# Mixture-of-experts matmuls in plain float32 instead of three float32r passes, with alternating weight buffers

**Trace summary.** One profiled execution on the slowest core, in us unless ns is written; L12 is line 12 of the kernel. 1 busy time (PEld: TensorE's weight loads), 2 busy tenths in 40 slices (PEclk: granted clock), 3 DMA queues, 4 the chain that ended last, 5 costly groups with the idle time before them and its releaser, 6 DMA issues. The chain is left out here.

```text
span 2000.8 us, 27465 instructions
## 1 busy us (share of the span) xinstructions
PE 1561.5 (78%) x9804; PEld 894.5 (45%) x9804; DVE 1160.1 (58%) x1939; ACT 841.2 (42%) x1180; POOL 670.1 (33%) x592
## 2 busy tenths in 40 slices
PE   5888898887739999967889888887989874456644
PEld 3445545442738788854425343433425331122212
DVE  5666677662343543425565565657574624988883
ACT  2555555553113443322233242424334333767763
POOL 1111111120042131012163635444462652455543
PEclk8899999999559999998869898888989876777877
DMA  5001000000334454223001010101000004000000
GB/s 206 33 34 34 32 11 31 22 2 14 138 117 167 153 195 166 103 92 128 12 23 34 1 35 1 33 1 35 12 23 2 2 1 152 0 21 10 10 21 21
DMA packets 38289, 106.47 MB, mean 53 GB/s; under 512 B 4400, under 2 KB 14640, under 8 KB 34224
## 3 DMA queue, kind: packets, MB, share of 16 engines
q1 hardware_dynamic: 29696, 85.41, 11.8%
q0 software_dynamic: 5760, 18.88, 3.0%
q10 hardware_dynamic: 2736, 0.86, 0.2%
HBM read 81.28 MB, written 23.07 MB: 52 GB/s over the span
## 5 line engine op out<-in xcount | busy, mean ns | idle before, releaser
L425 POOL TENSOR_TENSOR w_probs<-w_probs,w_window 128x512 int32<-128x512 int32 (+1 forms) x216 | 246.1, 1166 | 101.5 <-ACT w_probs L628 100.9
L628 ACT ACTIVATE w_probs<-ps 128x512 f32<-128x512 f32 (+1 forms) x256 | 131.1, 543 | 231.8 <-PE ps L737 231.0
L522 DVE TENSOR_REDUCE w_neg_max<-ps 128x2 f32<-128x512 f32 x256 | 171.6, 685 | 97.9 <-PE ps L720 95.5
L522 DVE TENSOR_REDUCE c_neg_max<-ps 128x2 f32<-128x512 f32 x256 | 164.9, 682 | 15.2 <-PE ps L709 14.3
L628 ACT ACTIVATE c_probs<-ps 128x512 f32<-128x512 f32 x256 | 131.0, 619 | 46.2 <-PE ps L737 45.9
L716 PE MATMUL ps<-w_kT,w_qT 99*64 99x256 bf16 x1024 | 118.6, 316 | 26.6 <-DVE w_neg_max L522 25.1
L737 PE MATMUL ps<-w_qT,w_kT 102*128 102x512 bf16 (+1 forms) x256 | 98.4, 429 | 21.7 <-DVE w_neg_max L522 16.6
L709 PE MATMUL ps<-c_kT,c_qT 96*128 96x256 bf16 x512 | 99.0, 285 | 20.6 <-DVE c_neg_max L522 13.6
L720 PE MATMUL ps<-w_mask_q,identb 128*128 128x512 bf16 x256 | 113.3, 443 | 0.0
L1667 PE MATMUL ps<-f_w,f_xqT 128*128 128x512 bf16 x256 | 88.1, 521 | 30.3 <-DVE f_h L1542 21.3
L760 PE MATMUL ps<-w_probs,w_v_tok 128*32 128x256 f32 (+1 forms) x1024 | 79.1, 439 | 41.1 <-DVE w_probs L529 29.6
(11 more groups left out here) (298 smaller groups left out, 3720.4 us busy)
## 6 DMA issues: line engine op xcount, KB each, us to landing
m_wgu<-in_m_wgu SPq DMA_DIRECT2D x8, 1408.0 KB, 6.2
y_d<-m_y SPq DMA_DIRECT2D x8, 1280.0 KB, 6.4
c_w_raw<-in_f_w SPq DMA_DIRECT2D x8, 1024.0 KB, 4.7
m_w_raw<-in_f_w SPq DMA_DIRECT2D x8, 1024.0 KB, 6.2
m_wd<-in_m_wd SPq DMA_DIRECT2D x8, 768.0 KB, 6.9
c_ctxT<-in_ctxT SPq DMA_DIRECT2D x8, 512.0 KB, 3.4
m_rows_d<-m_xn SPq DMA_DIRECT2D x8, 512.0 KB, 5.8
w_d<-m_w_int SPq DMA_DIRECT2D x8, 512.0 KB, 3.6
```

What stands on the lines that cost most here:

```text
L425: nc.gpsimd.tensor_tensor(w, w, masks_of(0, qn), ALU.mult).then_inc(in_window, 1)
L522: nc.vector.tensor_reduce(neg_max[:, t, h:h + 2], bank(*j).rearrange("p (h k) -> p h k", h=2), AX.X, ALU.max, negate=True).then_inc(done[j ...
L628: nc.scalar.activation(weights(n), src, ACT.Exp).then_inc(done[jobs.slot(j)], 1)
```

**Timings so far.**

- median time of 3 runs: 1998.71 us (1995.96 to 2003.05)
- profiled execution: 2000.8 us span
- PE busy: 1561.5 us (78%)
- DVE busy: 1160.1 us (58%)
- ACT busy: 841.2 us (42%)
- DMA: 106.47 MB, mean 53 GB/s

**Reference program.**

```python
def _L0_ffn_ref(x, Wr, Wg, Wu, Wd):      # N = 2048 tokens, E = 8 experts, H = 512, I = 352
    xf = x.reshape(N, Hh)
    logits = jnp.einsum('nh,eh->ne', xf, Wr)
    gate = jax.nn.softmax(logits, axis=-1)
    top2_val, top2_idx = jax.lax.top_k(gate, 2)
    ...
    keep = rank <= cap                   # cap = 640 tokens an expert
    w_assign = jnp.where(keep, flat_val, 0.0)
    comb = jnp.zeros((N, E), x.dtype).at[tok, flat_idx].add(w_assign)
    g = jax.nn.silu(jnp.einsum('nh,eih->eni', xf, Wg))
    u = jnp.einsum('nh,eih->eni', xf, Wu)
    out_e = jnp.einsum('eni,ehi->enh', g * u, Wd)
    y = jnp.einsum('ne,enh->nh', comb, out_e)
...
x = x + jnp.tanh(g_ffn[0]) * _L0_ffn_ref(_layernorm(x, axis=-1), ...)
```

**Modification.** The expert matmuls take the float32 weights, rows and hidden values as they are, in one plain float32 matmul for each three of before. All splits into high and low parts are gone from VectorE and ScalarE. Both weight tensors have two buffers that alternate by expert: the first two experts' weights are requested at the start of the layer, and those of expert e + 2 once the gate and up matmuls (or the down matmuls) of expert e are done. Before its work on expert e, VectorE now waits for the gathered rows of e before it overwrites their slot list, and GpSimd waits for the transposes of e before it gathers e + 2. Beside what is shown, only semaphores are renamed.

```diff
@@ -836,10 +836,9 @@
     settle = sb("m_settle", [P, 1])
     mine = [sb(f"m_mine{i}", [P, CT], I32) for i in range(2)]
     xg = [sb(f"m_xg{i}", [P, CT, DM]) for i in range(2)]
-    xgT = [sb("m_xgT_" + n, [P, KT, CAP], F32R) for n in ("hi", "lo")]
-    wgu = sb("m_wgu", [P, KT, 2, FF])
-    wgu_parts = [sb("m_wgu_" + n, [P, KT, 2, FF], F32R) for n in ("hi", "lo")]
-    wd = sb("m_wd", [P, FT, DM])
+    xgT = sb("m_xgT", [P, KT, CAP])
+    wgu = [sb(f"m_wgu{i}", [P, KT, 2, FF]) for i in range(2)]
+    wd = [sb(f"m_wd{i}", [P, FT, DM]) for i in range(2)]
     w_mean = sb("m_w_mean", [P, 2])
     w_abs = sb("m_w_abs", [P, 2])
     w_inv = sb("m_w_inv", [P, 2])
@@ -854,10 +853,8 @@
         row_hot = sb("m_row_hot", [P, ASSIGN, P], BF16, where=router)
         col_hot = sb("m_col_hot", [P, ASSIGN, EXPERTS * CT], where=router)
         col_token = sb("m_col_token", [P, ASSIGN, 2, EXPERTS * CT], BF16, where=router)
-    wd_parts = [sb("m_wd_" + n, [P, FT, DM], F32R) for n in ("hi", "lo")]
     act_g = sb("m_act_g", [P, 2, CAP])
     hT = sb("m_hT", [P, FT, CAP])
-    hT_parts = [sb("m_hT_" + n, [P, FT, CAP], F32R) for n in ("hi", "lo")]
     y = sb("m_y", [P, CT, DM])
 
...
@@ -903,34 +899,27 @@
 
         return not isinstance(e, int) or e < EXPERTS
 
-    def passes(weights, data):
-
-        return (weights[0], data[1]), (weights[1], data[0]), (weights[0], data[0])
-
     with nc.Block() as block:
         @block.sync
         def _(sp):
             sp.dma_start(wr[:, :, :], io["m_wr"]).then_inc(loaded, 16)
             sp.dma_start(upper[:, :], io["m_upper"]).then_inc(loaded, 16)
 
-            def load_wgu(e, split=None):
-                src = io["m_wgu"][bass.ds(e, 1)].rearrange("o p k g f -> (o p) k g f")
-                if split is not None:
-
-                    sp.wait_ge(wgu_split, split)
-                sp.dma_start(wgu[:, :, :, :], src).then_inc(wgu_loaded, 16)
-
-            def load_wd(e, split=None):
-                src = io["m_wd"][bass.ds(e, 1)].rearrange("o p k n -> (o p) k n")
-                if split is not None:
-                    sp.wait_ge(wd_split, split)
-                sp.dma_start(wd[:, :, :], src).then_inc(wd_loaded, 16)
+            def load_wgu(e, par):
+                sp.dma_start(wgu[par][:, :, :, :], io["m_wgu"][bass.ds(e, 1)].rearrange("o p k g f -> (o p) k g f")
+                             ).then_inc(wgu_loaded, 16)
+
+            def load_wd(e, par):
+                sp.dma_start(wd[par][:, :, :], io["m_wd"][bass.ds(e, 1)].rearrange("o p k n -> (o p) k n")
+                             ).then_inc(wd_loaded, 16)
 
             def load_w(e):
                 sp.dma_start(w_raw[:, :], io["f_w"][bass.ds(e, 1)].rearrange("o p n -> (o p) n")).then_inc(w_loaded, 16)
 
-            load_wgu(0)
-            load_wd(0)
+            load_wgu(0, 0)
+            load_wd(0, 0)
+            load_wgu(1, 1)
+            load_wd(1, 1)
             load_w(0)
 
             def store(b, par):
@@ -942,21 +931,21 @@
             with sp.Fori(0, BATCH // QUAD) as quad:
                 for i in range(QUAD):
                     store(quad * QUAD + i, i)
-            load_wgu(1, split=4)
 
             def expert(e, par, pair):
-                if is_there(e + 1):
-                    load_wd(e + 1, split=e * 2 + 2)
-
                 sp.wait_ge(w_made, e + 1)
                 sp.dma_start(kept.w_d.rearrange("c p n -> (c p) n")[bass.ds(e * P, P), :], w_int[:, :]).then_inc(w_stored, 16)
                 if is_there(e + 1):
                     load_w(e + 1)
                 if is_there(e + 2):
-                    load_wgu(e + 2, split=e * 4 + 8)
+                    last = 2 * FT - 1
+                    sp.wait_ge(g_full[G.slot(last)], G.nth(e, last) + 1)
+                    load_wgu(e + 2, par)
 
                 sp.wait_ge(y_done, e * CT + CT)
                 sp.dma_start(kept.y_d[bass.ds(e * CAP, CAP), :].rearrange("(c p) d -> p c d", p=P), y[:, :, :]).then_inc(y_stored, 16)
+                if is_there(e + 2):
+                    load_wd(e + 2, par)
 
             expert_rounds(sp, expert)
             sp.wait_ge(y_stored, EXPERTS * 16)
@@ -991,6 +980,7 @@
 
             def expert(e, par, pair):
                 if is_there(e + 2):
+                    pool.wait_ge(xg_full, e * CT + CT)
                     gather(e + 2, par)
 
                 pool.wait_ge(w_stored, e * 16)
@@ -1121,34 +1111,10 @@
                 my_slots(e, e)
                 my_scale(e, e)
 
-            def split_wgu(e, k):
-
-                part = slice(k * KT // 2, k * KT // 2 + KT // 2)
-
-                dve.wait_ge(wgu_loaded, e * 16 + 16)
-                nc.vector.tensor_copy(wgu_parts[0][:, part, :, :], wgu[:, part, :, :]).then_inc(wgu_split, 1)
-                dve.wait_ge(wgu_split, e * 4 + 2 * k + 1)
-                nc.vector.tensor_tensor(wgu_parts[1][:, part, :, :], wgu[:, part, :, :], wgu_parts[0][:, part, :, :].bitcast(F32),
-                                        ALU.subtract).then_inc(wgu_split, 1)
-
-            def x_lo(e, c):
-                cols = slice(c * P, c * P + P)
-                dve.wait_ge(x_hi, e * CT + c + 1)
-                nc.vector.tensor_tensor(xgT[1][:, :, cols], x_bank, xgT[0][:, :, cols].bitcast(F32), ALU.subtract).then_inc(x_split, 1)
-
-            for k in range(2):
-                split_wgu(0, k)
-            for c in range(CT):
-                x_lo(0, c)
-
             def expert(e, par, pair):
                 if is_there(e + 2):
-
+                    dve.wait_ge(gathered[par], pair * (CT * 16) + CT * 16)
                     my_slots(e + 2, par)
-                dve.wait_ge(wd_split, e * 2 + 1)
-                nc.vector.tensor_tensor(wd_parts[1][:, :, :], wd[:, :, :], wd_parts[0][:, :, :].bitcast(F32),
-                                        ALU.subtract).then_inc(wd_split, 1)
-
                 dve.wait_ge(w_rounded, e + 1)
                 nc.vector.tensor_scalar(w_raw[:, :], w_raw[:, :], MAGIC - 1.0, MAGIC + 1.0, ALU.max, ALU.min
                                         ).then_inc(w_clipped, 1)
@@ -1165,22 +1131,8 @@
                                             act_g[0:rows, i % 2, :].rearrange("p (a n) -> p a n", a=2),
                                             ALU.mult).then_inc(g_done[G.slot(j)], 1)
 
-                def split(i):
-                    rows = FROWS[i]
-                    dve.wait_ge(h_hi, e * FT + i + 1)
-                    nc.vector.tensor_tensor(hT_parts[1][0:rows, i, :], hT[0:rows, i, :], hT_parts[0][0:rows, i, :].bitcast(F32),
-                                            ALU.subtract).then_inc(h_split, 1)
-
                 for i in range(FT):
                     product(i)
-                    if i:
-                        split(i - 1)
-                split(FT - 1)
-                if is_there(e + 1):
-                    for c in range(CT):
-                        x_lo(e + 1, c)
-                        if c < 2:
-                            split_wgu(e + 1, c)
 
             expert_rounds(dve, expert)
 
@@ -1204,16 +1156,12 @@
 
             def x_part(e, c):
                 act.wait_ge(xg_full, e * CT + c + 1)
-                nc.scalar.activation(xgT[0][:, :, c * P:c * P + P], x_bank, ACT.Copy).then_inc(x_hi, 1)
+                nc.scalar.activation(xgT[:, :, c * P:c * P + P], x_bank, ACT.Copy).then_inc(xg_done, 1)
 
             for c in range(CT):
                 x_part(0, c)
 
             def expert(e, par, pair):
-
-                act.wait_ge(wd_loaded, e * 16 + 16)
-                nc.scalar.activation(wd_parts[0][:, :, :], wd[:, :, :], ACT.Copy).then_inc(wd_split, 1)
-
                 act.wait_ge(w_loaded, e * 16 + 16)
 
                 act.wait_ge(mine_done, e + 2 if is_there(e + 1) else e + 1)
@@ -1228,17 +1176,8 @@
                     nc.scalar.activation(act_g[0:rows, i % 2, :].rearrange("p (a n) -> p a n", a=2), g_banks(j, rows),
                                          ACT.Silu).then_inc(g_done[G.slot(j)], 1)
 
-                def hidden_hi(i):
-                    j = 2 * i + 1
-                    rows = FROWS[i]
-                    act.wait_ge(g_done[G.slot(j)], G.nth(e, j) + 1)
-                    nc.scalar.activation(hT_parts[0][0:rows, i, :], hT[0:rows, i, :], ACT.Copy).then_inc(h_hi, 1)
-
                 for i in range(FT):
                     gate_of(i)
-                    if i:
-                        hidden_hi(i - 1)
-                hidden_hi(FT - 1)
 
                 act.wait_ge(y_stored, e * 16)
                 for c in range(CT):
@@ -1294,7 +1233,7 @@
 
             def transposes_of(e, c, par):
 
-                pe.wait_ge(x_split, e * CT + c)
+                pe.wait_ge(xg_done, e * CT + c)
                 for k in range(KT):
                     op = nc.tensor.transpose(x_bank[:, k, :], xg[par][:, c, k * P:k * P + P], ident[:, :])
                 op.then_inc(xg_full, 1)
@@ -1304,20 +1243,18 @@
                 transposes_of(0, c, 0)
 
             def expert(e, par, pair):
```

(27 more changed lines are left out.)

**Effect.** The kernel now needs 1.8% more time.

The changed kernel takes 2036.69 us (median of 4 runs, 2026.6 to 2048.47) against 1997.34 us for the kernel before in the same comparison. The ratio is 1.0182, 95% interval 1.0136 to 1.0228. The profiled execution spans 2035.0 us, that of before 2000.8 us.

The account below looks back on a forecast made before the run. TensorE was taken to bound the expert stage: an expert falls from some 37 to 25 or 26 us, eight save 88 us, with perhaps 3 us saved at first rows and 3 us lost in the router, giving 1912 us (1898 to 1935).

Parts of the forecast that it names:

- Plain float32 with 512 columns takes 0.429 us: Expert matmuls: eight plain float32 matmuls in 3.43 us, 0.84 ns a column, so an estimated 0.268 us for 320 columns.
- 8.2 us less: Gate and up, per expert: 48 plain matmuls take 12.9 us where 144 float32r matmuls took 21.1 us.
- 4 us less: Down, per expert: a tile falls from 3.04 to about 2.1 us, five tiles save 4.5 us less some slack.
- the wait of about 1 us: First down tile of each expert: dropping the low part of the hidden rows removes a wait of about 1 us.
- 25 or 26 us an expert, and eight save 88 us: Expert stage: an expert goes from some 37 us to 25 or 26 us, and eight save 88 us.
- TensorE paces the experts: Expert stage: TensorE busy 47.93 of 50 us at clock 1.00, DMA at 0.57; VectorE and ScalarE wait for it.
- Removing the splits gives nothing directly, about 1 us an expert at the first down tile: VectorE and ScalarE splits mostly ran beside TensorE; only a wait of about 1 us an expert goes.
- The first gathered rows save 3 us, and the weight loads ahead of the row stores may cost the router 3 us: Before the experts: first rows save perhaps 3 us; two experts' weights queued ahead may cost 3 us in the router.
- DMA near 0.8 at the forecast pace, and still no limit: Expert stage: same traffic per expert, so DMA share rises from 0.57 to about 0.8, close to but below its limit.
- The clock falls under dense float32: Expert stage: lower clock doubles TensorE terms, expert about 46 us, kernel near 2070 us; chance of slower 0.04.

**Why the prediction was wrong.**

The forecast was 1912 us (1898 to 1935) for a kernel that takes 2036.7 us. The main cause of the measured outcome is the price of a plain float32 matmul on TensorE: 0.538 us for 320 columns against 0.147 us for one float32r pass, 3.67 times as much and so more than the three passes it replaces (0.440 us). In the down matmuls the same price makes a token tile of 3.04 us one of 3.53 us. The four combinations of format and structure, in time per expert, show it:

| | splits, single weight buffers | no splits, alternating buffers |
|---|---|---|
| three float32r passes | 36.9 us (kernel before, 1997.3 to 2004.1 us) | 35.8 us (1983.4 us) |
| plain float32 | 43.7 us (2053.6 us) | 43.0 us (changed kernel, 2036.7 us) |

The kernel before stands with its medians in the two comparisons. Down a column the format costs 6.8 and 7.2 us an expert; along a row the structure gives back 1.1 and 0.7 us. Only the first can make the layer longer.

**"Plain float32 with 512 columns takes 0.429 us": the step that failed.** A timeline row of the windowed attention showed eight float32 matmul records in 3.43 us, and they were taken for eight matmuls. They were four. The code of the cross attention issues 64 query matmuls (4 input blocks, 2 tiles, 8 batches), and the trace of the kernel before has this for them (one line's instructions: count, then shortest, median and longest duration in ns, then first and last start):

```profile
L662 PE MATMUL ps<-c_wq,c_xnT x128: 591/592/667, 20.0 to 403.4; 128*128 128x512 f32 x128
```

128 records for 64 matmuls: two each, so 0.86 us a matmul. One comparison of a count with a loop would have shown it ahead of the run. In the changed kernel the same holds: 768 records for 384 matmuls, and 240 for 120. The Trainium skill, "FP8 and Floating Point Precision", section "TensorE Precision Notes", says that true FP32 goes through the array in four passes, for the four products of high and low parts. The trace agrees: the measured 1.68 ns a column, at a granted clock of 1.00, is four columns' worth at 2.4 GHz (4 / 2.4 = 1.67 ns). It shows two records, and which passes lie in which it does not show.

With the right price the same sum would have had the right sign. Gate and up: 48 x 0.538 = 25.8 us against 21.1 us, 4.7 us more instead of 8.2 us less. Down: six records at 0.429 us, a measured tile of 3.53 instead of 3.04 us, five of them 2.4 us more instead of 4 us less. Less the wait of about 1 us, the expert becomes 6.1 us longer, which is what the trace has (43.0 against 36.9 us); eight experts make 49 us.

**"25 or 26 us an expert, and eight save 88 us": a slip beside it, and the smaller one.** The forecast's three savings, 8.2 us for gate and up, 4 us for down and 1 us for the wait, add up to 13.2 us an expert and 106 us for eight. It used 11 and 88 us and gave no reason. In the changed kernel with half the columns in each matmul, where a matmul takes what the forecast had assumed, an expert took 23.8 us, 13.1 us less than before, and the kernel 1883.7 us, below the lower end of the range (1898 us).

**TensorE paces the experts: right.** In the changed kernel it is busy 41.99 of the 42.98 us of an expert at a clock of 1.00, while the DMA engines are at 0.44. What its matmuls cost more therefore went into the time: the stage of the experts took 49.2 us more.

**Removing the splits gives nothing directly, about 1 us an expert at the first down tile: right.** With three float32r passes back and everything else as changed, an expert took 35.8 instead of 36.9 us, and the first down tile 3.02 instead of 4.06 us. VectorE's 101 us and ScalarE's 26 us of saved work are worth only that, plus the start.

**The first gathered rows save 3 us, and the weight loads ahead of the row stores may cost the router 3 us: both are there, and the sum came out 7.9 us better than the zero put down.** The first expert matmul came 7.9 us earlier: 3.6 us for the shorter chain of the five first tiles, 3.1 us for a shorter way from the routing to the first rows, and 1.1 us that were there before. The loss is in the trace too. VectorE waits for the row stores before it normalizes the second half of the tokens, in the kernel before and then in the changed one:

```profile
514.80 3.74 DVE L1024 TENSOR_SCALAR m_xn<-x,m_mv,m_rstd 128x512 f32 x8 [9.32 <-DMA m_rows_d<-m_xn]
```

```profile
521.00 3.74 DVE L1014 TENSOR_SCALAR m_xn<-x,m_mv,m_rstd 128x512 f32 x8 [15.25 <-DMA m_rows_d<-m_xn]
```

The wait is 5.9 us longer. TensorE, which was behind, felt less of it: it stood idle 1.58 us for these tokens, where the kernel before did not wait, and began their transposes at 521.61 instead of 519.62 us. In the same execution the granted clock from 520 to 540 us was 0.67 instead of 0.59, and the router's matmuls behind them took 8.8 instead of 11.0 us, so the router ended at 535.7 instead of 536.9 us. That the loss does not show in its end is the luck of this clock: with the new loads and three float32r passes put back TensorE stood idle 4.6 us at that place, with half the columns 0.5 us, and in the kernel before with only its matmuls made plain float32 it did not wait.

**DMA near 0.8 at the forecast pace, and still no limit: right, though the changed kernel never reached that pace.** With half the columns in each matmul the DMA engines were at 0.75 over three experts of 23.8 us each, so loads, gather and copies would have allowed the forecast pace.

**The clock falls under dense float32: did not happen.** The granted clock stayed at 1.00, its 2.4 GHz level, from 600 to 920 us. The kernel ended slower all the same, by the price of the matmul, and not by the clock, which had been named as the strongest way to a slower kernel.

**The rest of the kernel.** The code after this layer took 7.1 us less in the one profiled execution (1099.9 against 1107.0 us). The other three variants took 1102.9 us (new structure, three passes), 1106.8 us (old structure, plain float32) and 1093.7 us (half columns). It was shorter in every variant of the new structure, with one execution each; why was not tried and stays open.

**What to carry to other kernels.**

Before a duration is taken from a trace row, hold its count against the loops in the code: an instruction that leaves two records looks half as long as it is. On this chip three float32r passes over high and low parts cost TensorE 0.44 us for 320 columns and one plain float32 matmul 0.54 us, so where TensorE sets the pace the splits are worth their work on other engines, as long as those have the time. A change that joins two ideas should be priced one by one: here dropping the splits and alternating the buffers is the gain (0.9898 of the time before in the variant that kept three passes, though that gain can't be had with real low parts, which need the splits), and the format is the loss. Of the gain of 1.1 us an expert, 1.04 us is the wait for low parts at the first down tile; the second buffers alone were not tried.

**What the runs showed of the hardware that was not expected.**

- A plain float32 matmul leaves two matmul records and two weight loads; with 160 columns a record starts 0.136 us after the last, with 320 columns 0.269 us, with 512 columns 0.429 us. A float32 transpose of 128 columns against the identity leaves one record (20 an expert in the trace, as in the code).
- A float32r pass costs 0.147 us for 320 columns, 0.46 ns a column, a little above a quarter of the 1.68 ns of plain float32.
- Plain float32 matmuls filled 90% of an expert's time (25.84 us and five times 2.57 us, six records of 0.429 us, of 42.98 us) and the granted clock stayed at 1.00 from 600 to 920 us.
